# Transfers for two groups at a time in the edge loops and the feature sums of a four-layer graph network

**Profile.** How to read it: one execution, slowest core, us unless ns; L and a number is a source line. 1 busy time by engine, 2 the same in 40 slices (tenths; PEclk the granted TensorE clock), 3 DMA queues, 4 the chain that set the end, 5 groups by cost and what they waited for, 6 DMA issues and landing times. The chain is left out here.

```text
span 6646.7 us, 83780 instructions
## 1 busy us (share of the span) xinstructions
PE 4117.5 (62%) x16228; PEld 2539.4 (38%) x16229; DVE 3321.6 (50%) x7035; ACT 784.8 (12%) x2444; POOL 3446.1 (52%) x3349
## 2 busy tenths in 40 slices
PE   6869960004588558788884666888888854444431
PEld 5744430002233234444443553444444433333331
DVE  6876640008997445656566773222122145555556
ACT  1110000001100002222221001001010002222210
POOL 0058877774400007777772103655747727777761
PEclk6569985556699778888887997989999865555555
DMA  4311110001166447777774545767677643333331
GB/s 121 94 53 41 41 41 2 2 2 70 66 260 254 159 134 210 213 212 211 212 215 135 146 147 196 250 211 255 233 238 240 228 130 82 82 82 83 81 88 50
DMA packets 517443, 925.61 MB, mean 139 GB/s; under 512 B 100819, under 2 KB 349896, under 8 KB 476692
## 3 DMA queue, kind: packets, MB, share of 16 engines
q1 hardware_dynamic: 411438, 757.65, 34.7%
q0 software_dynamic: 105824, 165.90, 11.2%
HBM read 696.59 MB, written 226.65 MB: 139 GB/s over the span
## 5 line engine op out<-in xcount | busy, mean ns | idle before, releaser
L2655 POOL DMA_INDIRECT l_gathered<-l_table,l_st x816 | 775.3, 950 | 858.0 <-issue 780.0
L421 POOL DMA_INDIRECT by_src<-src_rec,src_pos x784 | 876.4, 1118 | 572.5 <-ACT attr_turned L723 333.8
L1742 POOL DMA_INDIRECT l_edges_by_src<-l_by_src,l_edges_st x816 | 788.4, 966 | 703.6 <-ACT l_edges_st L1782 455.2
L1742 POOL DMA_INDIRECT l_edges_by_src<-l_q,l_edges_st x816 | 773.0, 947 | 363.8 <-issue 242.6
L2724 PE MATMUL psum<-l_blocks,l_rows 128*128 128x512 f32 (+1 forms) x2016 | 811.8, 563 | 2.3 <-ACT l_rows L2666 2.3
L1821 PE MATMUL psum<-l_rows,l_edges_hot_t 128*128 x1632 | 443.5, 453 | 559.9 <-DVE l_scores L2794 524.9
L1640 PE MATMUL psum<-pair_hot_weight,pair_hot_dst 128*128 128x512 f32 x1200 | 645.9, 680 | 176.0 <-DVE pair_hot_dst L1630 162.0
L2683 DVE TENSOR_SCALAR l_hot<-iota,l_loc,l_weight 128x128 f32<-128x128 f32 x816 | 223.5, 358 | 919.9 <-PE psum L2740 916.2
L1821 PEld LDWEIGHTS psum<-l_rows,l_edges_hot_t 128*128 128x128 f32 x1632 | 379.5, 330 | 628.3 <-issue 628.3
L2724 PEld LDWEIGHTS psum<-l_blocks,l_rows 128*128 128x128 f32 x2016 | 371.8, 198 | 416.0 <-issue 411.2
L2189 PE MATMUL psum<-l_sum_counts,l_sum_rows 128*128 128x512 f32 (+1 forms) x1050 | 410.4, 554 | 132.9 <-DMA l_sum_counts<-counts 72.4
(11 more groups left out here) (481 smaller groups left out, 5667.4 us busy)
## 6 DMA issues: line engine op xcount, KB each, us to landing
l_blocks<-pair_blocks SPq DMA_DIRECT2D x216, 1024.0 KB, 5.5
l_sum_counts<-counts SPq DMA_DIRECT2D x75, 1600.0 KB, 8.3
pair_blocks<-pair_block SPq DMA_DIRECT2D x75, 1024.0 KB
l_edges_loc<-loc_by_tile SPq DMA_DIRECT2D x416, 128.0 KB, 3.1
l_rows<-l_edges_by_src SPq DMA_DIRECT2D x204, 256.0 KB
l_sum_rows<-l_rows SPq DMA_DIRECT2D x204, 256.0 KB, 2.6
attr_then_counts<-in_edge_attr SPq DMA_DIRECT2D x14, 1568.0 KB
counts<-attr_then_counts SPq DMA_DIRECT2D x13, 1600.0 KB
```

Of the source, the lines that this page charges most:

```text
L421: pool.indirect_dma_start(table, bass.IndirectOffsetOnAxis(ap=pos[:, e:e + 1], axis=0), rec[:, e, :], None).then_inc(s_out[g % R], 16)
L1742: pool.indirect_dma_start(a[:, r, g, :], None, table_src, bass.IndirectOffsetOnAxis(ap=st[:, r, g:g + 1], axis=0))\
L2655: pool.indirect_dma_start(sent[:, p, g, :], None, by_type, bass.IndirectOffsetOnAxis(ap=st[:, p, g:g + 1], axis=0))\
```

**Old kernel.**

| what | value |
|---|---|
| median of the runs | 6652.42 us |
| the profiled execution: its time, its span | 6648.76 us, 6646.7 us |
| PE matmul busy | 4117.5 us (62%) |
| DVE busy | 3321.6 us (50%) |
| ACT busy | 784.8 us (12%) |
| POOL busy | 3446.1 us (52%) |
| DMA queue of SyncE | 411438 packets, 757.65 MB |
| slot loads of the two edge loops | x416, 128.0 KB each |
| stores of gathered rows | x204, 256.0 KB each |
| loads of the feature sums | x204, 256.0 KB each |

**Task.**

```python
edge_index = jnp.stack([src, dst])
h = jnp.maximum(_layernorm(x, axis=-1), 0.0)
x = x + _L0_gnn_ref(h, src, dst)
h = jnp.maximum(_layernorm(x, axis=-1), 0.0)
x = x + _L1_gnn_ref(h, edge_index, L1_gnn_W, L1_gnn_att_src, L1_gnn_att_dst, L1_gnn_bias)
...
# in _L1_gnn_ref (graph attention):
h = (x @ W).reshape(n, H, C)
a_src = jnp.einsum('nhc,hc->nh', h, att_src)
a_dst = jnp.einsum('nhc,hc->nh', h, att_dst)
...
e = jax.nn.leaky_relu(a_src[src] + a_dst[dst], NEG_SLOPE)
m = jax.ops.segment_max(e, dst, num_segments=n)
...
ex = jnp.exp(e - m[dst])
denom = jax.ops.segment_sum(ex, dst, num_segments=n)
alpha = ex / denom[dst]
msg = h[src] * alpha[:, :, None]
out = jax.ops.segment_sum(msg, dst, num_segments=n)
```

**Change tried.** Slot loads, row stores and row loads are each made for two groups at once; the ring still has four places, and a semaphore now stands for two of them. Where the gather, VectorE or SyncE waited for a place, it waits for the pair of places. The DRAM tensor of the kept rows is laid out with the 8 tiles of a pair together in each partition.

```diff
@@ constants @@
+PAIR = 2
@@ window_sums @@
-        s_hot, s_used, s_row, s_msg = ([k.sem(f"{tag}_{name}{r}") for r in range(R)] for name in
-                                       ("hot", "summed", "streamed", "messages"))
+        s_hot, s_used, s_msg = ([k.sem(f"{tag}_{name}{r}") for r in range(R)] for name in ("hot", "summed", "messages"))
+        s_row = [k.sem(f"{tag}_streamed{q}") for q in range(R // PAIR)]
...
                 with sp.Fori(first, behind) as i:
-                    for r in range(R):
-                        sp.wait_ge(s_used[r], i + 1)
+                    for q in range(R // PAIR):
+                        for r in range(q * PAIR, (q + 1) * PAIR):
+                            sp.wait_ge(s_used[r], i + 1)
                         sp.nop(nofuse=True)
-                        sp.dma_start(rows[:, r, :, :],
-                                     stream[bass.ds(i * R + r, 1), :, :, :].rearrange("a p g c -> (a p) g c"))\
-                            .then_inc(s_row[r], 16)
+                        sp.dma_start(rows[:, q * PAIR:(q + 1) * PAIR, :, :].rearrange("p r g c -> p (r g) c"),
+                                     stream[bass.ds(i * (R // PAIR) + q, 1), :, :, :].rearrange("a p g c -> (a p) g c"))\
+                            .then_inc(s_row[q], 16)
...
-                v.wait_ge(s_row[r], i * 16 + 16)
+                v.wait_ge(s_row[r // PAIR], i * 16 + 16)
@@ edge_rows @@
-                        pool.wait_ge(s_kept[r], i * 16 + 1)
+                        pool.wait_ge(s_kept[r // PAIR], i * 16 + 1)
...
-                v.wait_ge(s_loc[ahead], (i + (1 if r == 0 else 2)) * 16)
+                v.wait_ge(s_loc[ahead // PAIR], (i + (1 if r == 0 else 2)) * 16)
...
             def group(n, r, i):
                 if r == 0:
                     turned.load(sp, i)
+                if r % PAIR < PAIR - 1:
+                    return
+                q = r // PAIR
                 sp.wait_ge(s_hot, n + 1)
                 sp.nop(nofuse=True)
-                sp.dma_start(loc[:, r, :], row(n + R)).then_inc(s_loc[r], 16)
+                sp.dma_start(loc[:, two(q), :].rearrange("p r e -> p (r e)"),
+                             k.loc_rows[bass.ds((n + (R - PAIR + 1)) * G, PAIR * G), :].rearrange("t e -> (t e)")
+                             .partition_broadcast(P)).then_inc(s_loc[q], 16)
                 if keep_rows is not None:
-                    sp.wait_ge(s_row[r], (i + 1) * (16 * G))
+                    for m in range(q * PAIR, (q + 1) * PAIR):
+                        sp.wait_ge(s_row[m], (i + 1) * (16 * G))
                     sp.nop(nofuse=True)
-                    sp.dma_start(keep_rows[bass.ds(n, 1), :, :, :].rearrange("a p g c -> (a p) g c"),
-                                 a[:, r, :, 0:D]).then_inc(s_kept[r], 16)
+                    sp.dma_start(keep_rows[bass.ds(i * (R // PAIR) + q, 1), :, :, :].rearrange("a p g c -> (a p) g c"),
+                                 a[:, two(q), :, 0:D].rearrange("p r g c -> p (r g) c")).then_inc(s_kept[q], 16)
@@ layer_gat @@
-    kept = nc.dram_tensor("l1_rows", [T // G, P, G, D], F32).ap()
+    kept = nc.dram_tensor("l1_rows", [T // (PAIR * G), P, PAIR * G, D], F32).ap()
```

More of the change, by code:

```diff
@@ L1703, in edge_rows @@
         s_hot, s_mm, s_done = (k.sem(f"{tag}_{name}") for name in ("hot", "by_dst_made", "consumed"))
-        s_st, s_loc, s_kept = ([k.sem(f"{tag}_{name}{r}") for r in range(R)] for name in ("staged", "loc_loaded", "kept"))
+        s_st = [k.sem(f"{tag}_staged{r}") for r in range(R)]
+        s_loc, s_kept = ([k.sem(f"{tag}_{name}{q}") for q in range(R // PAIR)] for name in ("loc_loaded", "kept"))
         s_row = k.pool_dma_sems(f"{tag}_gathered")
@@ L1753, in vector @@
             for r in range(AHEAD):
-                v.wait_ge(s_loc[r], 16)
+                v.wait_ge(s_loc[r // PAIR], 16)
                 one_hots(0, r)
@@ L1833, in sync @@
         def sync(sp):
-            row = lambda n: k.loc_rows[bass.ds(n * G, G), :].rearrange("t e -> (t e)").partition_broadcast(P)
+            two = lambda q: slice(q * PAIR, (q + 1) * PAIR)
             for s in s_kept:
                 sp.sem_inc(s, 1)
-            for r in range(R):
-                sp.dma_start(loc[:, r, :], k.loc_rows[r * G:(r + 1) * G, :].rearrange("t e -> (t e)")
-                             .partition_broadcast(P)).then_inc(s_loc[r], 16)
+            for q in range(R // PAIR):
+                sp.dma_start(loc[:, two(q), :].rearrange("p r e -> p (r e)"),
+                             k.loc_rows[q * (PAIR * G):(q + 1) * (PAIR * G), :].rearrange("t e -> (t e)")
+                             .partition_broadcast(P)).then_inc(s_loc[q], 16)
             turned.load_ends(sp)
@@ L1883, in sync @@
                 sp.wait_ge(s, 16 * W + 16)
-            for r in range(R):
-                sp.wait_ge(s_loc[r], 16 * steps + 16)
+            for q in range(R // PAIR):
+                sp.wait_ge(s_loc[q], 16 * steps + 16)
                 if keep_rows is not None:
-                    sp.wait_ge(s_kept[r], 16 * steps + 1)
+                    sp.wait_ge(s_kept[q], 16 * steps + 1)
         in_one_block(k, {"gpsimd": gpsimd, "vector": vector, "scalar": scalar, "tensor": tensor, "sync": sync})
```

**Effect.** Run time went up by 0.55%.

The changed kernel takes 6689.87 us (median of 8 runs, 6682.53 to 6701.53) against 6653.21 us before (8 runs): 1.0055 times as long, 95% interval 1.0044 to 1.0066, or 36.7 us more. The spans of the two profiled executions are 6688.6 and 6646.7 us. SyncE issues as intended: 208 slot loads of 256 KB instead of 416 of 128 KB, 102 stores and 102 loads of 512 KB instead of 204 of 256 KB each, with the same 757.6 MB on its queue in 365166 packets instead of 411438.

What follows compares the result with a forecast made beforehand. GpSimd's gathers were taken to bound the edge loops and TensorE to pace the feature sums. 10 us lost and 5 us given back in the first edge loop, plus some 15 us in the sums, gave +20 us: 6672 us, range 6644 to 6720.

Steps and rivals of the forecast that it cites:

- No change in the second edge loop: Edge loop of the third layer: only its slot loads are paired, so no change was expected.
- A few us lost in the first edge loop: First edge loop: gathers wait for 512 KB stores, late behind 1 MB block stores; 10 us lost, 5 us given back.
- Both terms: First edge loop: 10 us lost to gathers waiting for paired stores, 5 us given back as fewer issues disturb GpSimd.
- The ring of the feature sums: Feature sums: two halves make a round 7.6 us, 0.3 us more for each of 51 rounds, some 15 us slower.
- the forecast's own 1.8 us a group: Feature sums before: TensorE's 1.15 us of matmuls and 0.5 to 1.0 us of issue; 7.3 us for four groups.
- The way to the other side: Both rings hide their waits, gathers fall from 966 towards 940 ns, sums' loads smooth: 6635 us; chance of faster 0.12.

**Why the prediction was right in its direction and too small in its size.**

The kernel got slower by 36.7 us. The forecast was 20 us slower, 6672 us in a range of 6644 to 6720 us; the measured 6689.87 us lie inside it. The main cause is that the feature sums now load two groups at once into a ring of only two halves. A half can be loaded again only when TensorE has done both of its groups, and the 512 KB load then keeps VectorE and TensorE waiting: the stage went from 368.3 to 401.2 us, and with its loads alone put back to single groups it lasted 368.2 us and the kernel 6656.60 us, against 6656.31 us before the change.

**No change in the second edge loop.** It was said that GpSimd's gathers bound it and that paired slot loads would not be felt. This held: 1020.5 us from first to last gather before, 1021.7 us after.

**A few us lost in the first edge loop.** The argument was that a gather now waits for a 512 KB store that starts only when the second group is in, with 10 us of other gathers to cover it: 10 us lost now and then, 5 us given back since fewer issues disturb GpSimd. The cover was enough. The store landed in 3.7 us, and GpSimd's gaps put down to it come five times, each of the fixed 0.3 us. Nor was anything given back: a gather took 966 ns before and 970 ns after, with half as many slot loads and row stores by SyncE. Both terms were near nothing, and their forecast sum of 5 us was too much by as much. With all the paired transfers of the edge loops kept and only the sums put back, the kernel took the time of before, within 0.15%.

**The ring of the feature sums.** The chain of load 3.9, multiply 0.7, a gap of 0.2, one group 1.15 and the next 1.65 us was forecast to make a round of 7.6 us instead of 7.3. The trace shows 7.66 us at full clock, with 3.9 us from the end of the matmuls to the next multiply. The mechanism and the round after were right. The round before was set a little high: the forecast's own 1.8 us a group make 7.2 us and not 7.3, and 368.3 us for 51 rounds measure 7.2 us. So the ring costs 23 us and not 15. The changed kernel with its clock kept up by extra matmuls shows those 23 us (391.3 against 368.3 us). The Trainium skill, page "DMA: Bandwidth & Descriptors", section "Anatomy of one DMA — SWDGE (gpsimd) path", splits the time of a DMA that GpSimd issues into a fixed part of about 2 us and one that grows with the bytes. For these loads, which SyncE issues, the trace agrees in kind: the median went from 2.6 to 3.4 us for twice the bytes. Pairing gained nothing by that here, as the DMA engines were busy for only 0.52 of the stage and TensorE paced it.

**The term that was missed: TensorE's clock.** The forecast priced the stage at one clock. Before, the granted clock was 1.00 (2.4 GHz) in every stretch of 20 us from 3640 to 3880 us. After, it fell to 0.83 to 0.93 in eight of these twelve, that is to 1.2 GHz for part of the stretch. Before, three gaps of TensorE in four were 0.5 us and one, at the turn of its loop, 1.0 us. After, the gap ahead of every second group is 0.7 to 1.2 us in the rounds at full clock, and 1.3 to 2.3 us in most rounds with a dip. A round with slowed matmuls lasts 8.25 us instead of 7.66 us. With two unused matmuls put into that gap the clock stayed at 0.99 and the stage went from 401.2 to 391.3 us, so the clock's share is about 10 us (15 us by the medians of the kernel times, 6675.06 against 6689.87 us). Why a dip comes in one round and not in another is open: from 3740 to 3820 us the changed kernel shows the same gaps at 1.00. The Trainium skill describes the pattern on the page "TensorE: Matmul & The Clock Gate", section "HAM oscillation — how this bites in real kernels": a TensorE that waits for a DMA between short bursts of matmuls keeps falling back to half clock, and pays again in each burst. The trace agrees in kind, with much shorter waits than the 3 to 5 us of the example there, and with the clock down in some rounds only.

**The way to the other side did not come.** It was that smoother loads and gathers of 940 ns would end the kernel at 6635 us. The gathers did not get shorter (970 ns), and the ring of two halves did not hide its waits.

So the right direction came from the ring, the step that the forecast had right. In size two errors partly cancel: about 5 us too much for the first edge loop, and some 18 us too little for the feature sums, 8 of them in the round and 10 in the clock.

What told release and size apart: with single loads issued only when both groups of a pair were done, the stage took 373.5 us, 5 us more than before. It is the sum of the late release and the longer load that passes the slack. With six places instead of four, and the same 512 KB loads, the stage took 357.7 us and the kernel 6638.55 us, less than before the change (0.9975, interval 0.9966 to 0.9985). An estimated 8 us of that gain come from the loop's 34 turns instead of 51, each with a gap of TensorE that is 0.5 us longer than the others.

**What to carry to other kernels.**

Merging two transfers into one also halves the number of independent places in the ring that they fill. Before doing it, add up one place's round after the merge (load, first use, every use that must end before the release) and set it against the time that the bounding engine takes for the ring; if it is longer, add a place or keep the transfers single. Where the issuing engine mostly waits, fewer issues are worth little: before the change SyncE waited 622.8 us for gathers in the first edge loop, and pairing the transfers of both edge loops gained nothing (6656.60 against 6656.31 us). Price new gaps of TensorE twice: the waiting itself, and the clock that such gaps can cost. And when a test makes a ring longer, see whether it also makes the loop turn less often, since that gain is not the ring's.

**What the runs showed of the hardware.**

With gaps of 0.7 to 1.2 us before every second group of matmuls the granted clock fell again and again in parts of the stage (0.90 over 300 us) and stayed full in others; with three gaps of 0.5 us and one of 1.0 us in four it had been 0.99. Filling them with 0.6 us of matmuls that nobody reads kept the clock up and made the kernel 15 us faster than the change (6675.06 against 6689.87 us, from two sets of runs). Half as many slot loads and row stores by SyncE left GpSimd's gathers as they were (966 and 970 ns). A turn of TensorE's loop cost 0.5 us in this stage: its gap there was 1.0 us instead of 0.5 us.
